# Expert outputs by slot in plain transfers and gathered rows after them, a fifth Toeplitz slot, gate columns without taps

## The chip, the cores and the metric

The kernel runs on one core of a Trainium2 chip. Its five engines have a queue each: TensorE (PE; its weight loads are PEld), VectorE (DVE), ScalarE (ACT), GpSimd (POOL), and SyncE (SP), which only issues transfers. The metric is the device time of one execution in microseconds, as the median of the runs.

## The reference

All inputs are float32. There are three parts in a row, each adding to the residual rows:

```
# 1. mixer: u is (8, 1024, 128)
up = layernorm(u) @ w_in + b_in                      # 128 -> 384 columns
uc = causal depthwise convolution of up, 3 taps sf_w, + sf_b
x0, x1, v = split(uc, 3)
v = v * x1
v = fft_convolution(v, k)[:L] + v * filt_bias        # k from a small sine network, 512 long
x = u + (v * x0) @ w_out + b_out
# 2. experts (16, top 1, capacity 512 tokens each): gate = max softmax(layernorm(x) @ Wg + bg)
x = x + gate * (relu(layernorm(x) @ W1[e] + b1[e]) @ W2[e] + b2[e])     # if the token has a slot
# 3. recurrent block on layernorm(x), 512 wide
x_in, x_skip = silu(. @ W1 + b1), silu(. @ W2 + b2)
z = sigmoid(x_in @ Wz + bz);  h = scan((1 - z) * h + z * (x_in @ Wh + bh))
x = x + (x_skip + h) @ Wo + bo
# 4. experts once more, same weights
```

The kernel computes in products of high and low parts (`PARTS`: high x high, low x high, high x low, three matmuls for one product), for the accuracy of float32.

## The kernel before

The work stands in stages that are separate blocks: all engines finish one before the next begins.

**Tables, then mixer** (`build_mixer`, first block, lines 659 to 1091). A loop over 8 batches b of 1024 rows. VectorE takes statistics of the rows (`sums`, `stats`; the reciprocal root by ten chained small steps, `rsqrt_steps`), VectorE and ScalarE each normalise four of eight tiles (`norm`), TensorE transposes them (`transpose_x`), and ScalarE and VectorE write the high and low parts of the transposed batch (`columns_high`, `columns_low`). `rows_half` (line 783) computes x1 and v for half a batch: for each of four tiles of 128 rows one product with `BR` (the biases at the batch's edge: 35 rows, `BROWS`) and nine with `W` (three taps by three parts, the tap weights multiplied into the weights beforehand). `columns_half` (line 798) computes x0 transposed the same way: nine products of 512 columns per half, three taps by three parts. The product x1 * v goes through four steps per half (ScalarE `first_factor`, VectorE `signal`, ScalarE `signal_high`, VectorE `signal_low`) into `VT`, 16-bit high and low parts. In batches 0 to 3 the filter network runs beside it (`filter_layer` on TensorE, `filter_argument` and at last `filter_rows` on VectorE, `filter_sin` on ScalarE). The SP queue loads the inputs `U` two batches ahead, clears the slot tables (`clear`), and loads the first four Toeplitz slots when the filter is there.

**Toeplitz stage** (second block, lines 1094 to 1146). The convolution as products with Toeplitz matrices, 16 groups of 8 channels. Each group's matrices are loaded into one of four slots (`RING`), and VectorE fills the rest of the 128 partitions by copies (`fill_toeplitz`: one copy, two for the groups that are loaded short). Four fills are made already in the mixer's batches 4 to 7. ScalarE gathers the signal of a group (`VG`) and copies the result out into `Y`, a tile of its own. A slot is loaded anew when its group's products are done.

**Mixer output** (`build_mixer_out`). Per batch: multiply by x0, project, residual, statistics, gate logits, one-hot, slot numbers; the constant rows are added by products with 65 rows (`ROWS3`: three ones at partitions 0, 32, 64). GpSimd sends the rows (132 wide: row, mean, root, gate, token) to their slots by indirect transfers, 8 per batch, at line 391; SP stores the rows by token in `x1`.

**Experts** (`build_experts`, twice). A loop over 16 experts e, software-pipelined by steps. VectorE's `add` (line 1414) multiplies the output by the gate, adds the rows and copies the token numbers; GpSimd then sends 4 tiles of 128 rows of expert e to `out` by token, indirectly (line 1275). `add` waits until the sends of expert e-2 have landed. SP loads the weights of the experts and, in the first call (`ahead`), then the five recurrent weights. In the first call `out` is `x1`.

**Recurrent stage** (`build_recurrent`). 16 chunks c of 512 rows. SP loads `XB` (for the norm) three chunks ahead and `R` (for the residual) from `x1` by plain transfers, and stores the new rows. GpSimd adds scan and skip (`total`, 4 per chunk, line 1613) and sends the rows to the second experts' slots (`Router.pool_send`, 4 per chunk). TensorE, ScalarE and VectorE run a pipeline in which step c works on the gates of chunk c, on the inputs of c+1 and on the output of c-1. The loops over chunks are rolled, the first two and last two (SP: four) are written out.

## Time and profile before

| | us |
|---|---|
| median of 3 runs (1214.04 to 1218.58) | 1217.1 |
| profiled execution | 1214.52 |
| its span, first to last instruction | 1212.7 |

```profile
PE 1031.1 (85%) x6798; PEld 845.5 (70%) x6798; DVE 912.3 (75%) x2601; ACT 687.2 (57%) x1190; POOL 377.9 (31%) x341
```

```profile
PE   3999987777726998299999999999999999439994
PEld 2878877666715776178888888888888888327773
DVE  6676528958836998466788888888988877738994
ACT  1434355437726999265555555555565654129993
POOL 0000000005770666401123222323233332313777
PEclk9999998978757999699999999999999999659998
DMA  5438919954315335200000111111111000242231
```

The first line is the busy time of each engine; in the second block each digit is the busy share in tenths of one of 40 equal slices of the span (30.3 us). PEclk is the granted clock of TensorE, DMA the share of the transfer engines. The mixer lies in slices 1 to 6, the Toeplitz stage to 8, the mixer output to 12, the first experts to 16 or 17, the recurrent stage to 35, the second experts behind it. The dips of TensorE lie at the seams.

### The profile page before, as it was taken

What the parts mean: (1) busy time and instruction counts of PE and PEld (TensorE: products, weight loads), DVE (VectorE), ACT (ScalarE), POOL (GpSimd) and SP (SyncE); (2) the same over time, 40 slices, a digit from 0 to 9 for tenths busy, and PEclk for the clock granted to TensorE, in tenths of its full rate; (3) what the DMA queues carried; (4) which work ended last, traced back from release to release, by engine and by line L of the source; (5) the groups of instructions that cost most, each with busy time, mean ns of one, the idle gap of its engine ahead of it and who ended that gap; (6) DMA issues with size and microseconds to landing.
All of it is one profiled execution on the core that took longest, in us unless ns stands there. A gap on an engine that the chain in (4) does not pass through costs nothing. (4 is left out here: it accounts for less than half of the span.)

```text
span 1212.7 us, 21473 instructions
## 1 busy us (share of the span) xinstructions
PE 1031.1 (85%) x6798; PEld 845.5 (70%) x6798; DVE 912.3 (75%) x2601; ACT 687.2 (57%) x1190; POOL 377.9 (31%) x341
## 2 busy tenths in 40 slices
PE   3999987777726998299999999999999999439994
PEld 2878877666715776178888888888888888327773
DVE  6676528958836998466788888888988877738994
ACT  1434355437726999265555555555565654129993
POOL 0000000005770666401123222323233332313777
PEclk9999998978757999699999999999999999659998
DMA  5438919954315335200000111111111000242231
GB/s 133 107 84 161 189 22 195 177 173 126 100 34 187 116 96 169 69 18 4 15 16 29 31 33 33 33 31 31 31 31 31 21 21 21 65 155 92 86 92 46
DMA packets 117619, 94.11 MB, mean 78 GB/s; under 512 B 8536, under 2 KB 104648, under 8 KB 117570
## 3 DMA queue, kind: packets, MB, share of 16 engines
q1 hardware_dynamic: 108252, 80.45, 26.6%
q0 software_dynamic: 8192, 11.90, 3.1%
q10 hardware_dynamic: 1126, 1.14, 0.3%
q8 instruction: 25, 0.41, 0.2%
q14 instruction: 24, 0.20, 0.1%
HBM read 64.15 MB, written 34.47 MB: 81 GB/s over the span
## 5 line engine op out<-in xcount | busy, mean ns | idle before, releaser
L1613 POOL TENSOR_TENSOR b_sf<-b_h,b_sk 128x512 f32<-128x512 f32 x64 | 88.0, 1375 | 351.8 <-DVE b_h L1852 351.7
L1639 PE MATMUL b_pH<-b_xih,b_Wh_high 128*128 128x512 f32 x256 | 103.6, 405 | 0.0
L1411 DVE TENSOR_TENSOR e_htl<-e_hf,e_hth 128x512 fp32r<-128x512 f32 x128 | 86.3, 690 | 18.4 <-ACT e_hth L1360 18.3
L1639 PE MATMUL b_pZ<-b_xih,b_Wz_high 128*128 128x512 f32 x256 | 99.9, 390 | 0.0
L1639 PE MATMUL b_pH<-b_xih,b_Wh_low 128*128 128x512 f32 x256 | 99.9, 390 | 0.0
L1639 PE MATMUL b_pZ<-b_xih,b_Wz_low 128*128 128x512 f32 x256 | 99.8, 390 | 0.0
L1639 PE MATMUL b_pH<-b_xil,b_Wh_high 128*128 128x512 f32 x256 | 99.7, 389 | 0.0
L1639 PE MATMUL b_pZ<-b_xil,b_Wz_high 128*128 128x512 f32 x256 | 99.7, 389 | 0.0
L1359 ACT ACTIVATE e_hf<-e_pH,cols 128x512 f32<-128x512 f32 x128 | 92.8, 725 | 6.8 <-PE e_pH L1289 6.6
L1275 POOL DMA_INDIRECT out<-e_o,e_token x64 | 78.1, 1220 | 58.2 <-DVE e_o L1421 41.1
L1275 POOL DMA_INDIRECT x<-e_o,e_token x64 | 75.1, 1174 | 61.3 <-DVE e_o L1421 44.5
L1360 ACT ACTIVATE e_hth<-e_pH,cols 128x512 fp32r<-128x512 f32 x128 | 93.3, 729 | 0.0
L1768 ACT ACTIVATE b_z<-b_pZ,b_bz 128x512 f32<-128x512 f32 x64 | 44.2, 690 | 85.0 <-PE b_pZ L1639 79.5
L311 POOL DMA_INDIRECT slots<-b_rows,r_idx x64 | 69.9, 1092 | 63.7 <-DVE r_idx L298 50.3
L1755 ACT ACTIVATE b_sh<-b_sf 128x512 fp32r<-128x512 f32 x64 | 40.1, 626 | 85.3 <-POOL b_sf L1613 85.2
L795 PE MATMUL pV<-W,XNT 128*128 128x256 f32 x576 | 86.4, 296 | 0.0
L795 PEld LDWEIGHTS pV<-W,XNT 128*128 128x128 f32 x576 | 73.2, 192 | 8.7 <-issue 0.9
L391 POOL DMA_INDIRECT slots<-o_rows,o_idx x64 | 62.8, 981 | 49.5 <-DVE o_idx L596 29.9
L371 POOL MEMSET o_ones<- 128x128 bf16 x1 | 0.2, 205 | 243.9 <-POOLq L1094 243.9
L1125 PE MATMUL pY<-VG,toep 128*128 128x64 f16 (+4 forms) x1920 | 58.4, 191 | 20.3 <-issue 14.5
L1125 PEld LDWEIGHTS pY<-VG,toep 128*128 128x128 f16 x1920 | 57.6, 101 | 21.4 <-issue 15.0
L1830 DVE TENSOR_TENSOR b_sl<-b_sf,b_sh 128x512 fp32r<-128x512 f32 x64 | 44.1, 689 | 34.2 <-ACT b_sh L1755 32.8
(304 smaller groups left out, 2905.6 us busy)
## 6 DMA issues: line engine op xcount, KB each, us to landing
toep<-filt_rows SPq DMA_DIRECT2D x8, 1408.0 KB, 10.6
slots<-empty SPq DMA_DIRECT2D x8, 1056.0 KB, 13.9
w1f<-in_L_ffn_W SPq DMA_DIRECT2D x32, 256.0 KB, 3.2
w2f<-in_L_ffn_W SPq DMA_DIRECT2D x32, 256.0 KB, 2.9
e_rows<-slots SPq DMA_DIRECT2D x2, 3696.0 KB, 14.2
toep<-filt_rows SPq DMA_DIRECT2D x8, 736.0 KB, 8.8
U<-in_L_attn_a_u SPq DMA_DIRECT2D x8, 512.0 KB, 4.3
o_rows<-in_L_attn_a_u SPq DMA_DIRECT2D x8, 512.0 KB, 4.5
```

Source lines behind the costliest of these rows:

```text
L311: pool.indirect_dma_start(out=self.slots, out_offset=bass.IndirectOffsetOnAxis(ap=self.idx[:, par, j:j + 1], axis=0), in_=self.R[:, par, j ...
L391: pool.indirect_dma_start(out=slots, out_offset=bass.IndirectOffsetOnAxis(ap=idx[:, N * b + j:N * b + j + 1], axis=0), in_=R[:, N * b + j, ...
L795: last = pe.matmul(to, XNT[:, b % 2, xp, P * j + k:P * j + k + P], W[:, wp, k, D:3 * D], start=False, stop=k == 2 and (xp, wp) == PARTS[-1])
L1125: last = pe.matmul(pY[r][:, c, B * d:], toep[:, r, c, k, x0 - P * d:x0 - P * d + P], VG[:, r, v, c, 0:B * (TB - d)], start=d == 0 and (k, ...
L1275: pool.indirect_dma_start(out=out, out_offset=bass.IndirectOffsetOnAxis(ap=token[:, par, j:j + 1], axis=0), in_=O[:, par, j, :], in_offset ...
L1359: act.activation(HF[:, k, :], pH[k % 2][:], ACT.Relu, bias=bias)
L1360: act.activation(HT[0][:, par, k, :], pH[k % 2][:], ACT.Relu, bias=bias).then_inc(h_high, 1)
L1411: nc.vector.tensor_tensor(HT[1][:, par, k, :], HF[:, k, :], f32(HT[0][:, par, k, :]), ALU.subtract).then_inc(h_low, 1)
L1613: pool.tensor_tensor(SF[:, m, :], H[:, par, m, :], SK[:, par, m, :], ALU.add).then_inc(s_done, 1)
L1639: last = pe.matmul(dst, w[i], x[j], start=start and n == 0, stop=stop and n == len(PARTS) - 1)
L1768: act.activation(Z[:, m, :], pZ[:], ACT.Tanh, scale=0.5, bias=bz2[:, m:m + 1]).then_inc(z_read, 1)
L1830: nc.vector.tensor_tensor(S[1][:, m, :], SF[:, m, :], f32(S[0][:, m, :]), ALU.subtract).then_inc(sl, 1)
```

## The change

There are five parts. (1) The mixer's gate columns are computed without taps: `W` holds the plain weights for x0, so `columns_half` has three products per half; `gate_columns` multiplies by the last tap, and VectorE adds the other two taps from PSUM one batch later (`gate_taps`). (2) `BROWS` becomes 128 and `ROWS3` 128; the further rows are zero. (3) The reciprocal root of the mixer's norm and the low part of the signal move to GpSimd (`root`, `signal_low`), and the order within a batch is changed on TensorE, ScalarE and VectorE. (4) The Toeplitz stage has a fifth slot (`RING = PRE + 1`), five result tiles in PSUM, two early fills and not four; `Y` lies in `VT`'s memory, with the channels in another order. (5) The first experts write their output by slot, one plain store of 256 KB per expert, issued by SP between the loads of the weights; `x1` has 8192 rows by slot ahead of 8192 rows by token (those of tokens without a slot count). A table `place` says for each token which row is its own. The recurrent stage's GpSimd gathers `XB` by it, four indirect transfers per chunk, each ahead of or behind a `total`; SP copies `XB` out to `by_token` and loads `R` from there.

```
-RING = 4
+PRE = 4
+RING = PRE + 1
-BROWS = 35
+EARLY = 2
+BROWS = 128
...
-    ROWS3 = 2 * (P // 4) + 1
+    ROWS3 = P
...
                 def columns_half(b, h):
                     if b:
-                        pe.wait_ge(x0_done, 2 * b + h - 1)
-                    for k in range(3):
-                        for xp, wp in PARTS:
-                            last = pe.matmul(pX0[...], W[:, wp, k, 0:D], XNT[..., FREE * h + k:FREE * h + k + FREE], ...)
+                        pe.wait_ge(x0_taps, 2 * b)
+                    for xp, wp in PARTS:
+                        last = pe.matmul(pX0[...], W[:, wp, 0:D], XNT[..., FREE * h + 2:FREE * h + 2 + FREE], ...)
...
                 for b in range(B):                       # TensorE
                     rows_half(b, 0)
-                    rows_half(b, 1)
                     if b + 1 < B:
                         transpose_x(b + 1)
+                    rows_half(b, 1)
...
+                def gate_taps(b):                        # VectorE
+                    dve.wait_ge(x0_done, 2 * b + 2)
+                    for k in (1, 0):
+                        n = 2 - k
+                        if n == 2:
+                            dve.wait_ge(x0_taps, 2 * b + 1)
+                        at = X0T[:, b * L + n:b * L + L]
+                        nc.vector.scalar_tensor_tensor(at, pX0[:, 0:L - n], sfw[:, 0, k:k + 1], at, ALU.mult, ALU.add
+                                                       ).then_inc(x0_taps, 1)
...
+                def root(b):                             # GpSimd
+                    pool.wait_ge(n_chain, (b + 1) * row_moments_steps(TB))
+                    if b:
+                        pool.wait_ge(xn_ready, 2 * b)
+                    pool.tensor_tensor(sm[:, 1, :], sm[:, 3, :], power[:].broadcast_to([P, TB]), ALU.pow).then_inc(rooted, 1)
+                    pool.wait_ge(rooted, 2 * b + 1)
+                    pool.tensor_tensor(sm[:, 2, :], sm[:, 0, :], sm[:, 1, :], ALU.mult).then_inc(rooted, 1)
+                def signal_low(b, h):
+                    pool.wait_ge(vhi_ready, 2 * b + h + 1)
+                    pool.tensor_tensor(VT[:, HT * h:HT * h + HT, b, 1, :], VV[:], VT[..., b, 0, :], ALU.subtract).then_inc(vlo_ready, 1)
...
                     if b == 3:                           # VectorE, batch b, after norm(b + 1)
                         filter_rows()
+                    if b:
+                        gate_taps(b - 1)
                     signal(b, 0)
+                    if b + 1 < B:
+                        for h in range(2):
+                            columns_low(b + 1, h)
+                    if b + 2 < B:
+                        stats(b + 2, sums(b + 2))
                     signal(b, 1)
+                    if b >= B - EARLY:
+                        fill_toeplitz(dve, b - (B - EARLY))
+                gate_taps(B - 1)
...
             def _(sp):                                   # Toeplitz stage
-                for g in range(RING, NG):
-                    sp.wait_ge(conv_done, g - RING + 1)
+                for g in range(PRE, NG):
+                    if g >= RING:
+                        sp.wait_ge(conv_done, g - RING + 1)
                     load_toeplitz(sp, g)
...
+            def store(e, par):                           # first experts, SP
+                sp.wait_ge(o_ready, e + 3)
+                sp.dma_start(by_slot[:, e], O[:, par]).then_inc(sent[par], 16)
...
             if ahead:
+                with sp.Fori(2, NE // 2) as i:
+                    for par in range(2):
+                        load(2 * i + par, par)
+                        store(2 * i + par - 4, par)
                 ahead.load(sp, ins)
+                for e in range(NE - 4, NE):
+                    store(e, e % 2)
...
+            def copy_out(c, par):                        # recurrent stage, SP
+                sp.wait_ge(x_landed[par], CT * (turn(c, par) + 16))
+                sp.dma_start(one(xin, c), XB[:, par]).then_inc(r_landed[par], 16)
             def step(c, par):
                 if exists(c - 2):
                     store(c - 2, par)
...
+                    residual(c, par)
+                if exists(c + 3):
+                    copy_out(c + 3, 1 - par)
...
+            def gather(c, par, j):                       # recurrent stage, GpSimd
+                at = place[:, CT * c + j:CT * c + j + 1] if isinstance(c, int) else spot[:, par, j:j + 1]
+                pool.indirect_dma_start(out=XB[:, par, j, :], in_=x, in_offset=bass.IndirectOffsetOnAxis(ap=at, axis=0),
+                                        bounds_check=last_row, oob_is_err=False).then_inc(x_landed[par], 16)
...
                 total(c, par, 0)
                 if exists(c - 3):
                     rt.pool_send(pool, c - 3, 1 - par, range(CT // 2, CT))
+                if exists(c + 3):
+                    free(c + 3, 1 - par)
                 for m in range(1, EC):
+                    if exists(c + 3):
+                        gather(c + 3, 1 - par, m - 1)
                     total(c, par, m)
+                if exists(c + 3):
+                    gather(c + 3, 1 - par, EC - 1)
```

## Rows read from the trace of the kernel before

**Rows 1.** windows: stretch, length, busy us (instructions) per engine, clock, DMA share, GB/s

```profile
120.00:140.00 20.00, 20.00 (x121) 16.43 (x121) 12.93 (x40) 8.31 (x18) 0.00 (x0) 1.00 1.19 198
...
200.00:220.00 20.00, 14.81 (x506) 14.55 (x503) 19.50 (x7) 11.59 (x14) 0.00 (x0) 0.90 1.04 193
...
620.00:640.00 20.00, 20.00 (x98) 16.68 (x97) 18.50 (x52) 13.21 (x23) 9.08 (x7) 1.00 0.18 54
```

**Rows 2.** timeline, weight loads: start, us, engine, line, operation, [idle <-releaser]

```profile
68.06 0.18 PEld L792 LDWEIGHTS pV<-BR,IND 35*128 35x128 f32 x1
...
68.37 1.12 PEld L795 LDWEIGHTS pV<-W,XNT 128*128 128x128 f32 x9
...
69.62 0.18 PEld L792 LDWEIGHTS pV<-BR,IND 35*128 35x128 f32 x1
```

**Rows 3.** timeline of TensorE in the mixer output, products of 65 rows

```profile
272.59 0.38 PE L450 MATMUL o_pO<-o_bias,o_ones 65*128 65x512 bf16 x1
...
272.80 1.05 PE L453 MATMUL o_pO<-o_w_out,o_zt 128*128 128x128 f32 x8
```

**Rows 4.** timeline of TensorE, gate columns of a batch and two batch starts

```profile
78.10 4.02 PEld L805 LDWEIGHTS pX<-XNT,W 128*128 128x128 f32 x18
...
136.24 0.38 PE L792 MATMUL pV<-BR,IND 35*128 35x256 f32 x1
...
153.82 0.38 PE L792 MATMUL pV<-BR,IND 35*128 35x256 f32 x1
```

**Rows 5.** one batch of the mixer as a window (columns as in Rows 1)

```profile
101.03:118.58 17.55, 17.55 (x107) 14.53 (x106) 11.83 (x37) 6.76 (x14) 0.00 (x0) 1.00 0.82 166
```

**Rows 6.** groups by shape, mixer, line 955: busy us, mean ns | idle before, releaser

```profile
L955 DVE TENSOR_TENSOR VT<-VV,VT 128x512 f16<-128x512 f32 x16 | 11.0, 686 | 2.8 <-ACT VT L882 2.1
```

**Rows 7.** timeline of VectorE and ScalarE: a pass over 1024 columns, a filter argument

```profile
69.94 0.63 ACT L858 ACTIVATE toep<-toep 64x512 f32<-64x512 f32 x1 [3.06 <-DVE toep L972]
...
251.41 1.28 DVE L527 SCALAR_TENSOR_TENSOR o_zt<-o_pZ,ascale,X0T 128x1024 f32<-128x1024 f32 x1 [0.33 <-PE o_pZ L442]
```

**Rows 8.** timeline of GpSimd and VectorE in a chunk of the recurrent stage

```profile
721.22 1.29 POOL L1613 TENSOR_TENSOR b_sf<-b_h,b_sk 128x512 f32<-128x512 f32 x1 [4.30 <-DVE b_h L1852]
...
721.85 0.75 DVE L289 SCALAR_TENSOR_TENSOR r_lg<-r_lg 128x64 f32<-128x64 f32 x1
...
727.71 0.85 DVE L146 BATCH_NORM_STATS2 b_st<-b_xb 128x6 f32<-128x128 f32 x4
```

**Rows 9.** timeline at the start of the Toeplitz stage

```profile
171.72 7.88 ACT L1135 ACTIVATE VG<-VT 128x512 f16<-128x512 f16 x8 [0.33 <-PEq L655]
...
178.15 52.78 SPq L644 DMA_DIRECT2D toep<-filt_rows  x12
...
184.45 3.09 DVE L651 COPY toep<-toep 32x11264 f16<-32x11264 f16 x1 [15.21 <-DMA toep<-filt_rows]
```

**Rows 10.** groups by line and shape, Toeplitz stage: VectorE's fills

```profile
L653 DVE COPY toep<-toep 64x10240 f16<-64x10240 f16 x12 | 33.6, 2822 | 0.5 <-DMA toep<-filt_rows 0.2
...
L651 DVE COPY toep<-toep 32x11264 f16<-32x11264 f16 x8 | 24.7, 3086 | 16.4 <-DMA toep<-filt_rows 16.2
```

**Rows 11.** line 391: min/median/max ns, first and last start us, indirect sends

```profile
L391 POOL DMA_INDIRECT slots<-o_rows,o_idx x64: 966/971/1133, 282.5 to 363.9; - x64
```

**Rows 12.** timeline from the first experts' end to the recurrent stage

```profile
481.97 0.17 DVE L1418 COPY e_token<-e_rows 128x4 int32<-128x4 int32 x1 [2.69 <-DMA x<-e_o,e_token]
...
491.08 0.17 DVE L1418 COPY e_token<-e_rows 128x4 int32<-128x4 int32 x1 [1.26 <-DMA x<-e_o,e_token]
...
500.33 0.97 POOL L1275 DMA_INDIRECT x<-e_o,e_token  x1 [0.30 <-issue]
...
503.02 0.93 SPq L1577 DMA_DIRECT2D b_xb<-x  x2
...
507.12 0.87 DVE L146 BATCH_NORM_STATS2 b_st<-b_xb 128x6 f32<-128x128 f32 x4 [1.30 <-DMA b_xb<-x]
```

**Rows 13.** DMA issues: sizes and time to landing of a plain store

```profile
out<-b_rows SPq DMA_DIRECT2D x16, 256.0 KB, 3.2
```

More of the change, by code:

```diff
@@ L160, in row_stats_end, with row_moments, row_moments_steps @@
     ch.link(nc.vector.scalar_tensor_tensor(var, mean, -1.0, rstd, ALU.mult, ALU.mult))
+def row_moments(nc, ch, st, sm):
+    ch.wait()
+    minus, total, tmp, var = (sm[:, k, :] for k in range(4))
+    ch.step(nc.vector.tensor_tensor(minus, st[:, :, 1], st[:, :, 4], ALU.add))
+    ch.step(nc.vector.tensor_tensor(tmp, st[:, :, 1], st[:, :, 4], ALU.subtract))
+    ch.link(nc.vector.scalar_tensor_tensor(var, st[:, :, 2], D * EPS, st[:, :, 5], ALU.add, ALU.add))
+    ch.step(nc.vector.tensor_scalar(minus, minus, -0.5, None, ALU.mult))
+    ch.link(nc.vector.scalar_tensor_tensor(tmp, tmp, 0.25, tmp, ALU.mult, ALU.mult))
+    ch.step(nc.vector.scalar_tensor_tensor(var, var, 1.0 / D, tmp, ALU.mult, ALU.add))
+def row_moments_steps(n):
+    return n + 6
 def row_stats_steps(n):
@@ L860, in norm @@
                 def norm(b):
[L861 removed]
+                    act.wait_ge(rooted, 2 * b + 2)
                     if b:
@@ L1109, in _ @@
             def _(dve):
-                for g in range(RING, NG):
+                for g in range(EARLY, NG):
                     fill_toeplitz(dve, g)
@@ L1114, in _, with group @@
             def _(pe):
+                def group(r, n):
+                    pe.wait_ge(vg_ready, n)
+                    pe.wait_ge(toep_ready, n)
+                    pe.wait_ge(y_ready, n)
+                    x0 = FL + HP
+                    for c in range(CH):
+                        for d in range(TB // 2 + 1):
+                            for k, v in PARTS:
+                                last = pe.matmul(pY[r][:, c, B * d:], slots[r][:, c, k, x0 - P * d:x0 - P * d + P],
+                                                 VG[:, r, v, c, 0:B * (TB - d)],
+                                                 start=d == 0 and (k, v) == PARTS[0],
+                                                 stop=d == TB // 2 and (k, v) == PARTS[-1])
+                    last.then_inc(conv_done, 1)
                 pe.sem_inc(y_ready, RING)
@@ L1441, in step @@
                     add(e - 2, par, not isinstance(e, int) or e >= 4)
+            if ahead:
+                nc.vector.scalar_tensor_tensor(keep["place"][:], keep["tables"]["token"][:], float(NE * CAP), keep["place"][:],
+                                               ALU.add, ALU.min)
             dve.wait_ge(first_rows, 16)
@@ L1515, in _, with build_recurrent @@
             nc.vector.tensor_copy(t["tri16"][:], tri[:])
-def build_recurrent(nc, weights, x, out, slots, keep, loads):
+def build_recurrent(nc, weights, x, by_token, out, slots, keep, loads):
     ident, cols = keep["ident"], keep["cols"]
@@ L1894, in _ @@
             dve.wait_ge(weights.low, 5)
-            chunks(dve, step)
+            chunks(dve, step, last=4)
             low_sum(NC - 1, EC - 1)
```

254 lines of the change are left out of this document (151 added, 103 removed).

## The prediction

> **What bounds the kernel now.** I read the windows over the span first, then the timelines at the seams of the stages, then the waits, and last the chain. The chain followed back from the last instruction reaches only to the second experts (1076 us), so it says nothing of the stages that change. The kernel is a row of stages that don't overlap, and each has its own bound. Mixer (0 to 171 us): TensorE is busy without a gap at full clock, VectorE 12.9 of 20 us [rows 1]. Toeplitz stage (to 250): VectorE 19.5 of 20 us and the DMA share over 1, TensorE waits [rows 1]. Mixer output (to 366): GpSimd issues 64 indirect sends without a pause from 282.5 to 363.9 us, 1.29 us each, behind a start of 32 us [rows 11]. First experts (to 503): the sends run on after the computing [rows 12]. Recurrent stage (to 1040): TensorE 20.00 of 20 us [rows 1]. Second experts: their steps are not edited.
>
> **Mixer: 35 rows become 128.** Each of the 8 row tiles of a batch is one product with BR (35 rows) and nine with W (128 rows). The tile takes 69.62 - 68.06 = 1.56 us. Inside it nine loads take 1.12 us, which is (1.12 - 0.18) / 8 = 0.1175 us from start to start, but 0.31 us pass from the load of BR to the first of W, and about as much on the way back [rows 2]. Ten products at the even pitch are 1.175 us, so 0.385 us of the tile are the two changes of the row count. With 65 rows there is no such gap: the next product starts 0.21 us after one of 512 columns, its streaming time at 2.4 GHz [rows 3]. So I take it that the gap comes from the small row count and goes with BROWS=128, while ROWS3 from 65 to 128 brings nothing. 64 tiles by 0.385 = 24.6 us. Bounds: 0 (the gap stays) to 24.6.
>
> **Mixer: gate columns without taps.** 18 products of 512 columns become 6 per batch. 18 loads span 4.02 us, (4.02 - 0.18) / 17 = 0.226 us each [rows 4]; 12 fewer are 2.71 us, over 8 batches 21.7 us. In exchange VectorE gets two passes over 1023 and 1022 columns from PSUM; the nearest row is 128x1024 from PSUM with one SBUF operand, 1.28 us [rows 7]. Signal-low leaves VectorE for GpSimd (two of 0.686 us [rows 6]), the ten steps of the root and the one after it leave too. VectorE's batch: 11.83 us less the fill of 2.82 (moved to the last two batches) less 1.37 plus 2.56 = 10.2 us, with the root steps not even counted off [rows 5, 6, 10]. TensorE's batch: 153.82 - 136.24 = 17.58 us [rows 4], less 3.08 and 2.71 = 11.8 us. TensorE still bounds it, 1.6 us or more above VectorE, where no filter layer is in the batch. With one, VectorE has at least the 3.1 us that ScalarE waits for [rows 7], about 3.5, on top: 13.7 us at most. So in four batches (three arguments, then the filter rows) I give back 1 us each: +4 us. The taps of the last batch run behind the last fill and hold the stage's end by +2 us (2.56 less what TensorE's short last columns give). Sum of the mixer: -24.6 - 21.7 + 4 + 2 = -40.3 us.
>
> **What GpSimd gets.** Two subtractions per batch (128x512; its addition of that size takes 1.29 us [rows 8]), a power and a product on 8 columns. No row shows a power; from below it is a small VectorE step (0.2 us, as the steps of the old chain), from above a full addition of 1.3 us. I take 0.6: about 4 us of 11.8, hidden behind the rows of the next half; if it took 1.3 the norm two batches on is still ready before its transposes. What is exposed is the lock between the two engines: a VectorE step with two SBUF operands took 0.75 us, not 0.2, while GpSimd added [rows 8]. That is up to one such stall per batch on VectorE, inside its spare time. The Trainium skill, "SBUF — State Buffer", Who interferes with whom, has this as an exclusive lock, and a copy in a 2-port mode would hold GpSimd as long: the two fills of 2.82 us would then each hold one subtraction by as much. By that the sum would be 1 to 3 us less good; I leave it in the range.
>
> **Toeplitz stage: a fifth slot.** Only two fills are made early now, so two of 2.82 us move into this stage; but VectorE sits there for 12.7 us before its first fill (171.72 to 184.45), the landing of a load that was issued at 178.15, after the first group [rows 9]. The fifth slot is free at once, so the load lands 6.3 us after the stage's start, not 12.7, and the two fills lie in that wait. The rest is VectorE's 12 x 2.82 + 8 x 3.09 = 58.6 us [rows 10], the same as before. The gain is at most 6.4 us; the transfers are as full as VectorE [rows 1], so I take 4.5. Bounds: 0 to 6.4, and below zero (-3) if the wider strides of the ScalarE gathers cost time: five of them are now ahead of the first result. The clearings of the slots stand in the same queue ahead of it (share 1.19 of the transfers at 120 to 140 us [rows 1]); they start earlier too, with the batch that releases them, and should end near the new start. If they run over it, this gain is what goes.
>
> **Mixer output:** the sends stay, at the same pace behind the same start: 0 (bounds +1, -2).
>
> **First experts' end.** Before: VectorE waits 2.69 us for a send at 481.97 and 1.26 at 491.08, GpSimd issues its last send at 500.33, the next stage begins at 503.02 [rows 12]. Without sends the last add starts at 491.08 - 2.69 - 1.26 = 487.1, takes 1.1, its plain store of 256 KB lands in 3.2 us [rows 13]: 491.5, and the next stage begins near 492: -11.0 us. In steady state ScalarE bounds the experts, so the dropped token copies (0.17 us) give nothing. On the SP queue the store of expert e-4 stands before the load of W1 of e+1 and delays it by some 3 us; it is needed a whole step later: 0. The five recurrent weights stand behind store 11 and ahead of store 12; at worst +1.
>
> **Recurrent stage.** Its first rows came 4.1 us after the start (503.02 to 507.12). Now four indirect gathers are issued 1.28 us apart (0.97 and 0.30 of issue [rows 12]) and land some 2.4 us after the last: 6.6 us, +2.5. The second chunk's rows land 5.1 us after the first chunk's, behind the first chunk's own steps. Then 64 gathers in all: four are 5.1 us per chunk of some 32 ((1040 - 515) / 16), and GpSimd is busy 9.08 of 20 us where it is fullest [rows 1]; each gather stands between two additions that wait for VectorE's scans, and delays none. The last gather of a chunk is issued by 722.7 and its statistics begin at 727.71 [rows 8]: 2.6 us to spare. One copy of four elements on VectorE, 0.15 us, hidden by 1.5 us of idle per 20 [rows 1]. Body 0 (bounds 0 to +3), tail 0. Boundary and start together: -11.0 + 2.5 = -8.5 us.
>
> **Sum.** -40.3 - 4.5 - 8.5 = -53.3 us. The profiled execution took 1214.5 us (span 1212.7), so 1161.2; it lies 2.6 below the median of the runs shown, 1217.1, so 1163.8: I say 1164.
>
> **Rivals.**
> 1. The edit doesn't do what it says: the gap of 0.31 us isn't the row count but the opening of an accumulation group. For it: both gaps sit at such an opening. Against: the products of 65 rows open groups too, without a gap. 24.6 us of gain are lost, but TensorE at 14.9 us then covers the filter batches (3 back): 1164 + 21.6 = 1186.
> 2. The chain over four engines (ScalarE x1, VectorE product, ScalarE high, GpSimd low, then root and norm) bounds the batch, not TensorE. For it: GpSimd's price is open and its lock is real. 2 us per batch by 8: 1180.
> 3. The change gains more: VectorE's cover in the filter batches is complete (-4), Toeplitz -6.4 in full, the first experts shed waits earlier in the stage (-3): 1155 or less.
> 4. Slower than before: the gathers read scattered rows from DRAM and land late, each chunk's statistics wait, and the wait passes through VectorE to the gates and TensorE. It costs landing - 2.4 - 2.6 - VectorE's idle (some 2.5 per chunk). To cancel 53 us it must cost 3.3 per chunk, so the point is a landing of 10.8 us; at 12 us the time is 1164 + 16 x 4.5 = 1236. Against: the sends, the same size, land within 2.7 us [rows 12].
>
> **How the numbers follow.** Forecast 0.57 (own range 1155 to 1173), rival 1 0.12, rival 2 0.18, rival 3 0.09, rival 4 0.04, mostly past its point. The range 1151 to 1189 leaves out rival 4, the deep part of rival 3 and cases in which 1 and 2 fall together. Half a per cent (6 us) is what a measurement can tell: faster 0.96, same 0.01, slower 0.03.
>
> **What would show it.** Loads of BR and W at one pitch of 0.117 us, a tile of 1.17; batches 4 to 6 of about 11.8 us; the Toeplitz stage starting near 131 and lasting near 74 us; its first fill of a loaded slot about 6 us after the start; the next stage after the first experts starting 11 us closer to their last product; the first statistics there 6.6 us after its start; TensorE still 20 of 20 us in the recurrent body. Batches at 14 to 15 us with TensorE gapless mean rival 1; with gaps in TensorE, rival 2; VectorE waiting for gathers in the body, rival 4.

## The result and the profile after

The changed kernel takes 1168.6 us (median of 4 runs, 1167.2 to 1169.4) against 1217.3 us (1214.0 to 1218.6): a ratio of 0.9602, 95% interval 0.9581 to 0.9623. The forecast was 1164 us. Its profiled execution spans 1166.8 us (before: 1212.7), so the sum of the stages below is -45.9 us where the prediction's sum was -53.3; the medians differ by 48.7.

The seams are the first rows of each stage in the timelines: ScalarE's first gather of the signal, TensorE's first transpose of the mixer output, the first load of rows of either experts, and VectorE's first step of the recurrent stage. Times in us:

| stage | before | after | difference | forecast |
|---|---|---|---|---|
| mixer | 171.72 | 131.95 | -39.8 | -40.3 |
| Toeplitz stage | 78.6 | 76.6 | -2.0 | -4.5 |
| mixer output | 116.2 | 117.6 | +1.4 | 0 |
| first experts | 136.6 | 124.6 | -12.0 | -11.0 |
| recurrent stage | 573.3 | 581.4 | +8.1 | +2.5 |
| second experts | 136.3 | 134.7 | -1.6 | 0 |

By the page's line of busy times TensorE has 988.1 us, 43 less than before, VectorE 912.8 us, as much as before, and GpSimd 409.1 us, 31 more.

Timeline of the weight loads, one row tile of the mixer (start, us, engine, line, operation; a name with x9 is nine loads). It answers [rows 2]:

```profile
61.31 0.19 PEld L848 LDWEIGHTS pV<-BR,IND 128*128 128x128 f32 x1
61.43 1.12 PEld L851 LDWEIGHTS pV<-W,XNT 128*128 128x128 f32 x9
62.49 0.19 PEld L848 LDWEIGHTS pV<-BR,IND 128*128 128x128 f32 x1
```

The load of BR is 0.12 us ahead of the first of W, no longer 0.31 us, and a tile takes 62.49 - 61.31 = 1.18 us instead of 1.56. Timeline of TensorE, gate columns of batches 5 and 6, against [rows 4]:

```profile
102.09 1.55 PE L861 MATMUL pX<-XNT,W 128*128 128x512 f32 x6
...
113.79 1.56 PE L861 MATMUL pX<-XNT,W 128*128 128x512 f32 x6
```

Six products per batch, and a batch is 11.70 us (forecast 11.8, before 17.58). Timeline of all engines from the mixer's last half to the first loaded fill, against [rows 9]:

```profile
124.57 1.55 PE L861 MATMUL pX<-XNT,W 128*128 128x512 f32 x6
...
126.13 2.82 DVE L673 COPY toep<-toep 64x10240 f16<-64x10240 f16 x1
...
126.84 3.13 POOL L810 TENSOR_TENSOR VT<-VV,VT 128x512 f16<-128x512 f32 x1 [3.53 <-ACT VT L939]
...
128.98 2.60 DVE L1017 SCALAR_TENSOR_TENSOR X0T<-pX,sfw,X0T 128x1023 f32<-128x1023 f32 x2
...
131.95 10.06 ACT L1209 ACTIVATE VG<-VT 128x512 f16<-128x512 f16 x10 [3.37 <-PEq L675]
...
138.31 3.09 DVE L671 COPY toep<-toep 32x11264 f16<-32x11264 f16 x1 [0.77 <-DMA toep<-filt_rows]
```

Two things are to be seen. The stage begins 131.95 - 126.12 = 5.8 us behind TensorE's last gate column (124.57 + 1.55; before, 171.72 - (166.33 + 4.33) = 1.1 us), because VectorE first fills a slot and then makes two passes over the taps. And GpSimd's subtraction beside the fill took 3.13 us instead of 1.17. The first loaded fill starts 6.4 us after the stage (before 12.7), as forecast.

Timelines of batches 3 and 4 in the mixer, around TensorE's only real wait from batch 1 on:

```profile
67.29 1.94 DVE L995 TENSOR_SCALAR XN<-U,sm 128x128 f32<-128x128 f32 x4 [1.43 <-POOL sm L806]
...
80.13 1.64 POOL L804 TENSOR_TENSOR sm<-sm,power 128x8 f32<-128x8 f32 x1 [1.83 <-DVE sm L174]
...
82.08 1.94 DVE L995 TENSOR_SCALAR XN<-U,sm 128x128 f32<-128x128 f32 x4 [1.43 <-POOL sm L806]
...
83.02 1.65 ACT L922 ACTIVATE XN<-U,sm 128x128 f32<-128x128 f32 x4
...
84.72 1.09 PE L836 MATMUL pT<-ident,XN 128*128 128x128 f32 x8 [1.72 <-ACT XN L922]
```

GpSimd's power takes 1.64 us, and VectorE's norm waits 1.43 us for it, in batch 3 (at 67.29 us) and again in batch 4 (at 82.08 us). TensorE stands for 1.72 us, but for ScalarE's half of the norm, and that half has no wait of its own ahead of it: it follows ScalarE's gate columns, and these follow VectorE's signal product. What reaches TensorE is therefore how late VectorE comes out of batch 3; e12 below bears this out.

Waits in the Toeplitz stage (waited for: total us, times, longest):

```profile
DVE toep L671 <- DMA toep<-filt_rows: 3.4, 5, 1.0
...
DVE toep L673 <- DMA toep<-filt_rows: 2.9, 2, 2.6
```

Timeline at the start of the recurrent stage, against [rows 8, 12]:

```profile
450.68 0.17 DVE L1957 TENSOR_SCALAR b_bz<-cols 128x4 f32<-128x4 f32 x1 [1.85 <-PEq L1282]
...
451.61 2.71 POOL L1743 DMA_INDIRECT b_xb<-x,place  x1 [127.11 <-issue]
...
457.24 0.99 POOL L1743 DMA_INDIRECT b_xb<-x,place  x1 [0.30 <-issue]
...
459.82 0.29 DVE L148 BATCH_NORM_STATS2 b_st<-b_xb 128x6 f32<-128x128 f32 x1 [6.41 <-DMA b_xb<-x,place]
```

The first statistics come 459.82 - 450.68 = 9.1 us after the start; it was 4.0, and I had forecast 6.6. The last of the four issues starts 2.6 us ahead of them, as forecast; but the first issue begins 0.9 us into the stage and takes 2.71 us, not 0.97 us.

Timeline of TensorE, first product of pZ and first product of the last chunk's output in the recurrent body:

```profile
476.45 0.39 PE L1795 MATMUL b_pZ<-b_xih,b_Wz_high 128*128 128x512 f32 x1
...
992.20 0.47 PE L1795 MATMUL b_pY<-b_sh,b_Wo_high 128*128 128x512 f32 x1
```

Between these two lie 515.75 us; before, the same two were at 523.63 and 1036.71, 513.08 us apart: +2.7. In e8, the same kernel once more, they are 517.31 us apart (476.52 and 993.83 us): +4.2.

### The profile page after: what moved, and what is told of

The parts are those of the page before. It is cut to its first block and busy times, and to the rows that moved or that the text cites. A ratio compares the mean times of both kernels' runs of the same rounds, so it can differ in the third digit from the quotient of the medians.

```text
span 1166.8 us, 21208 instructions
## 1 busy us (share of the span) xinstructions
PE 988.1 (85%) x6702; PEld 822.7 (71%) x6702; DVE 912.8 (78%) x2512; ACT 687.7 (59%) x1190; POOL 409.1 (35%) x374
## 3 DMA queue, kind: packets, MB, share of 16 engines
q0 software_dynamic: 8192, 12.71, 3.8%
q10 hardware_dynamic: 1228, 1.19, 0.3%
## 5 line engine op out<-in xcount | busy, mean ns | idle before, releaser
L1370 POOL DMA_INDIRECT out<-e_o,e_token x64 | 74.9, 1171 | 60.0 <-DVE e_o L1517 43.8
L1743 POOL DMA_INDIRECT b_xb<-x,place x32 | 35.3, 1103 | 154.5 <-issue 131.4
L409 POOL DMA_INDIRECT slots<-o_rows,place x64 | 62.9, 982 | 50.6 <-DVE place L614 31.0
L851 PE MATMUL pV<-W,XNT 128*128 128x256 f32 x576 | 78.1, 285 | 0.0
L1904 ACT ACTIVATE b_xf<-b_pU,cols 128x512 f32<-128x512 f32 x64 | 43.6, 682 | 33.4 <-PE b_pU L1795 33.3
```

The source lines that it names most:

```text
L409: pool.indirect_dma_start(out=slots, out_offset=bass.IndirectOffsetOnAxis(ap=idx[:, N * b + j:N * b + j + 1], axis=0), in_=R[:, N * b + j, ...
L851: last = pe.matmul(to, XNT[:, b % 2, xp, P * j + k:P * j + k + P], W[:, wp, D + TC * k:D + TC * k + TC], start=False, stop=k == 2 and (xp, ...
L1370: pool.indirect_dma_start(out=out, out_offset=bass.IndirectOffsetOnAxis(ap=token[:, par, j:j + 1], axis=0), in_=O[:, par, j, :], in_offset ...
```

## Experiments

Twelve runs, each timed beside the kernel before on its chip: medians of 4 or 5 executions, and a single one for e11. "After" is the changed kernel.

| run | median us | ratio to before (95%) |
|---|---|---|
| e1 after, 35 rows | 1191.2 | 0.979 (0.977 to 0.982) |
| e2 after, 65 rows | 1171.7 | 0.963 (0.961 to 0.965) |
| e3 before, 128 rows | 1191.5 | 0.980 (0.977 to 0.982) |
| e4 after, no power | 1166.0 | 0.958 (0.956 to 0.960) |
| e5 after, by token | 1173.8 | 0.965 (0.963 to 0.967) |
| e6 after, four slots | 1176.1 | 0.966 (0.964 to 0.968) |
| e7 after, last columns inside | 1169.4 | 0.962 (0.960 to 0.964) |
| e8 after again | 1170.4 | 0.964 (0.961 to 0.966) |
| e9 after, filter rows later | 1174.5 | 0.966 (0.964 to 0.969) |
| e10 e9 and e7 | 1173.8 | 0.965 (0.963 to 0.968) |
| e11 after, light loads | 1166.8 | one execution |
| e12 after, statistics first, and e7 | 1165.0 | 0.958 (0.956 to 0.960) |

**Is the gap the row count?** e1, e2 and e3:

```diff
-BROWS = 128     # e1: 35, e2: 65, in the changed kernel
+BROWS = 35
```
```diff
-BROWS = 35      # e3: in the kernel before
+BROWS = 128
```

In e3 two small scratch views also move back, behind the longer rows.

> The changed kernel with BROWS = 35 again, nothing else. My theory (the gap belongs to the change of the row count between the product with BR and those with W): each of the 64 row tiles takes 0.385 us more, 24.6 us of TensorE time; the stalls of TensorE in the early batches (periods 12.9, 13.0 and 13.7 us against 11.7 in the changed kernel, 4.5 us in all) vanish under the longer batches, so about +20 us: 1189 us (1185 to 1193), batches 4 to 6 at 14.8 us. Rival 1 (the gap is the opening of an accumulation group, and something else in the mixer took it away): no change, 1168.6 us, the loads at an even pitch of 0.117 us still.

> The changed kernel with BROWS = 65. If the gap goes at once above 64 rows, as the 65-row products of the mixer output suggest: no change, 1168.6 us within 2 us, even pitch of the loads. If the gap comes with any difference in the row count between neighbouring products: as with 35 rows, some 1189 us. If it shrinks with the rows in between: 1172 to 1182 us.

> The kernel before with BROWS = 128 and nothing else of the change (two small scratch views lie further back). My term: 64 tiles by 0.385 = -24.6 us, TensorE's batch 17.58 - 3.08 = 14.5 us. VectorE's own batch of 11.8 us stays under it, but with a filter layer it has 15.3 us, which gives back up to 0.8 us in each of four batches: 1217.3 - 24.6 + 0 to 3.2 = 1193 to 1196 us. If most of the mixer's gain came from the dropped taps and this edit brought less than its term: 1200 us or more.

e1, timeline of the weight loads:

```profile
61.84 0.18 PEld L848 LDWEIGHTS pV<-BR,IND 35*128 35x128 f32 x1
62.15 1.12 PEld L851 LDWEIGHTS pV<-W,XNT 128*128 128x128 f32 x9
```

The gap is back: 0.31 us ahead of W, a tile of 1.57 us, batches of 14.9 us (102.53 to 117.41 us between two starts of the gate columns), and +22.6 us in the median. I had expected +20, as I took the 12.9 us of the early batches for waiting that would vanish. They are 15.8 us here, without any wait of TensorE: what vanishes is the wait of batch 4 alone. In e3, timeline of TensorE:

```profile
99.77 4.47 PE L806 MATMUL pX<-XNT,W 128*128 128x512 f32 x18
...
114.25 4.48 PE L806 MATMUL pX<-XNT,W 128*128 128x512 f32 x18
```

Batches of 14.48 us where 14.5 were expected, and 1191.5 against 1216.4 us, -24.9 for a term of -24.6: nothing was given back, and the run lies below its expectation of 1193 to 1196. In batches 1 to 3 the distance is 15.7 us, not VectorE's 15.3: TensorE's own filter layer is the 1.2 us more, and before the change it was there too. Rival 1 is out: an accumulation group opens 64 times in all of these kernels.

e2, timelines of the weight loads and of TensorE in batch 4:

```profile
61.57 0.19 PEld L848 LDWEIGHTS pV<-BR,IND 65*128 65x128 f32 x1
61.69 1.13 PEld L851 LDWEIGHTS pV<-W,XNT 128*128 128x128 f32 x9
...
85.75 1.09 PE L836 MATMUL pT<-ident,XN 128*128 128x128 f32 x8 [2.46 <-ACT XN L922]
```

With 65 rows the pitch is that of 128 (0.12 us ahead of W, a tile of 1.18): the gap is there with 35 rows and gone with 65; row counts in between weren't run. Still e2 took 3.1 us more than expected (1.3 us more than e8, the changed kernel run again). Most of that isn't the rows: TensorE waited 2.46 us in batch 4, not 1.72, and the windows behind the wait (columns: stretch, length, busy us of PE, PEld, DVE, ACT, POOL, granted clock, DMA share, GB/s) show the clock:

```profile
84.00:86.00 2.00, 0.25 (x2) 0.25 (x3) 2.00 (x5) 2.00 (x6) 0.19 (x1) 1.00 1.07 194
86.00:88.00 2.00, 2.00 (x15) 2.00 (x14) 1.97 (x3) 1.27 (x3) 0.00 (x0) 0.71 0.45 122
88.00:90.00 2.00, 2.00 (x12) 2.00 (x11) 2.00 (x7) 0.63 (x1) 1.11 (x1) 0.50 1.13 289
```

From 86 to 90 us the granted clock is 0.71 and 0.50 (0.50 is 1.2 GHz), behind a stretch in which TensorE was busy 0.25 of 2 us. Batch 4 took 15.93 us instead of 13.65 us.

**Is GpSimd's power hidden?** e4 leaves out the root of the variance:

```diff
-pool.tensor_tensor(sm[:, 1, :], sm[:, 3, :], power[:].broadcast_to([P, TB]), ALU.pow).then_inc(rooted, 1)
+pool.tensor_tensor(sm[:, 1, :], sm[:, 3, :], power[:].broadcast_to([P, TB]), ALU.mult).then_inc(rooted, 1)
```

> The changed kernel with GpSimd's power (1.63 us on 128x8) turned into a product of the same tiles (near 0.2 us); the root of the variance is left out. If the power holds the norm and through it TensorE (rival 2 in one batch: TensorE waits 1.72 us at 83.0 us for the transposes of batch 5): 1.4 us less on the chain to the norm, the wait goes, and perhaps a little of batches 1 and 2: 1165.5 to 1167.5 us. If VectorE's own work with the filter rows is the cause and GpSimd's part is hidden: 1168.6 us, the wait still there.

Timelines of GpSimd and of TensorE in batch 4:

```profile
77.23 0.20 POOL L804 TENSOR_TENSOR sm<-sm,power 128x8 f32<-128x8 f32 x1 [1.83 <-DVE sm L174]
...
82.57 1.04 PE L836 MATMUL pT<-ident,XN 128*128 128x128 f32 x8
```

A product of that shape takes 0.20 us. TensorE's wait for the transposes is gone (no number in brackets), batch 4 is 11.70 us, and the kernel 2.6 us faster than the first measurement of the changed one, 4.5 than the second (e8). So the power wasn't hidden: rival 2 was partly true, at one place. The edit takes away two things at once. VectorE's norm no longer waits, and it takes 1.11 us in every batch; in the changed kernel it takes 1.94 to 1.97 us from batch 2 on, beside GpSimd's subtraction.

**What do the by-slot rows bring?** e5 takes back this whole part (the experts' stores, the gathers, `by_token`) and keeps the mixer and the Toeplitz stage as changed:

```diff
-sp.dma_start(by_slot[:, ...], O[:, par])                 # first experts, plain
-pool.indirect_dma_start(out=XB[:, par, j, :], in_=x, in_offset=... place ...)
+pool.indirect_dma_start(out=out, out_offset=... token ..., in_=O[:, par, j, :])
+sp.dma_start(XB[:, par], xin[c])                         # recurrent stage, plain
```

> The changed kernel with the mixer and the Toeplitz stage as changed, but the first experts' rows sent to their tokens and loaded plainly, as before. By my forecast this part brought -11.0 + 2.5 = -8.5 us, so 1168.6 + 8.5 = 1177 us. By the trace of the changed kernel it brought less: -12.0 us in the first experts, +5.1 at the start of the recurrent stage (first statistics 9.1 us after it instead of 4.0), +2.7 in its body, +0.3 at the seam behind, together -3.8 us: 1172.4 us. If the part brings nothing or costs: 1168.6 us or less.

1173.8 us: the part brings 3.4 to 5.2 us (e8, first measurement), not 8.5. By the seams of e5 the first experts take 137.8 us (after: 124.6) and the recurrent stage 573.0 (after: 581.4). The two products of the body are at 482.92 and 995.93 us in e5: 513.0 us, as before. So the 2.7 us of the body (4.2 in e8) belong to the gathers and what comes with them. In the body of the changed kernel TensorE waits six times, 1.7 us in all (2.9 in e8), for VectorE's low part of the transposed rows; before it was twice, 0.4 us. Windows between the two products (stretch, length, busy us of PE, PEld, DVE, ACT, POOL, clock, DMA share, GB/s), e5 and then the changed kernel:

```profile
482.92:995.93 513.01, 510.75 (x2482) 420.99 (x2480) 422.48 (x1290) 291.28 (x494) 143.52 (x114) 1.00 0.09 25
```

```profile
476.45:992.20 515.75, 512.47 (x2482) 420.83 (x2480) 425.81 (x1300) 291.28 (x494) 201.12 (x166) 1.00 0.11 32
```

VectorE has 3.3 us more to do, and 4.9 in e8 (427.38). Ten steps are new, the copies of four elements into `spot`: 1.7 us. The rest are short steps of the statistics that take longer: the first one took 1.35 us instead of 0.60 in 8 of 14 chunks (e5: in 6), and in e8 another took 0.46 instead of 0.17 six times. The long ones at 648 us (e8) and 695 us (before) stand beside an addition of GpSimd. So VectorE's time grew about as the body did; that the one gives the other is argued, no run takes out the copy alone.

**What does the fifth slot bring?** e6 goes back to four slots and four early fills:

```diff
-RING = PRE + 1
-EARLY = 2
+RING = PRE
+EARLY = 4
...
```

> The changed kernel with four Toeplitz slots and four early fills again, as before. By my forecast the fifth slot brought 4.5 us: 1173 us. By the trace the stage went from 78.6 to 76.5 us, so +2.0 us, and the two fills of 2.82 us that return to the mixer's batches 4 and 5 find VectorE with some 2 us of idle there: another 0 to 3 us. 1170.6 to 1173.6 us. If the fifth slot bought nothing that four early fills didn't: 1168.6 us.

1176.1 us, 5.6 to 7.5 more, above every expectation. The Toeplitz stage takes 79.5 us, 2.9 more than in the changed kernel's first execution and 4.2 more than in its second (75.3, e8). The mixer ends 3.3 us later, but only a third of that is the fills. TensorE's wait of 2.51 us in batch 4, with a granted clock of 0.50 behind it, ends at 85.50 us, and the first early fill starts at 94.12 us; e2, with the same wait and clock and no fill before batch 6, ends its mixer at 134.59 us, 0.7 us ahead of e6. What the fills add are batches 5 and 6 of 11.95 and 12.57 us instead of 11.71 and 11.70: 1.1 us. The second of them falls on GpSimd's power at 105.69 us, which takes 3.42 us instead of 1.63; VectorE's norm waits for it, and TensorE 0.64 us for the norm. So the slot is worth most in its own stage, and about 1 us in the mixer.

e11 asks what is left there. It cuts the four long loads; a quarter of the rows of their groups is left out:

```diff
-r, n, w = g % RING, *((QP, TW + HP + QP) if short(g) else (HP, TW + HP))
+r, n, w = g % RING, *((QP, TW + HP + QP) if g >= PRE else (HP, TW + HP))
```

> The changed kernel with the four long Toeplitz loads (1408 KB each) cut to the length of the short ones (736 KB), VectorE's fills as they were; a quarter of the rows of these four groups is left out. If the transfers hold VectorE up behind its first loaded fill (it waited 5.6 us in the stage after that one): the waits shrink to under 2 us and the stage goes from 76.5 us to 71 to 73 us. If VectorE's own 64.2 us and the order of the slots give the stage: less than 1 us of change.

Waits of VectorE in its Toeplitz stage, all there are for loads:

```profile
DVE toep L671 <- DMA toep<-filt_rows: 2.1, 2, 1.6
```

2.1 us instead of 6.3, and the stage takes 72.2 us instead of 76.6 (75.3 in e8), in one execution. With the slot free at once, the transfers are the next to be late.

**The mixer's tail.** e7 puts the last batch's gate columns between its halves and the early fills where VectorE stood idle for 3.7 and 4.0 us:

```diff
 # TensorE and ScalarE, b == B - 1: columns_half / gate_columns ahead of the second half
 # VectorE
+                    if b >= B - EARLY:
+                        fill_toeplitz(dve, b - (B - EARLY))
+                    if b == B - 1:
+                        gate_taps(b)
                     signal(b, 1)
-                    if b >= B - EARLY:
-                        fill_toeplitz(dve, b - (B - EARLY))
-                gate_taps(B - 1)
```

> The changed kernel with the last batch's gate columns between its two halves of rows, its taps ahead of the last signal product, and each of the two early fills ahead of the batch's last signal product, where VectorE stood idle for 3.7 and 4.0 us. The stage's end hangs now on fill (to 128.95 us) and two taps (to 131.58 us) behind the last rows; with this it hangs on ScalarE, VectorE, ScalarE and GpSimd behind the last rows at 126.7 us: 129.9 us. Theory (the tail of the mixer cost 4.7 us, not 2): -1.7 us, 1167 us. Rival (TensorE waits for the taps of batch 6 before the columns, and loses what the tail gains): 1168.6 us.

Timeline of e7:

```profile
132.92 2.06 ACT L1218 ACTIVATE VG<-VT 128x512 f16<-128x512 f16 x2 [1.64 <-PEq L675]
```

From batch 5's columns to the stage's start are 132.92 - 104.50 = 28.4 us (after: 131.95 - 102.09 = 29.9): the tail gives 1.4 us, TensorE's new wait of 0.45 us ahead of the last columns included. Yet the kernel isn't faster than the changed one: in this execution batch 4 had the longer wait (2.49 us) and a clock of 0.62 and 0.53 behind it. That is not the edit, as the changed kernel itself shows when run again:

> The changed kernel itself once more, as the neighbour of the next two on the same chip: 1168.6 us (1167 to 1171). If a stall of TensorE in batch 4 of the mixer is followed by a lower granted clock in some executions and not in others (it was in three of the kernels run so far), single executions should lie in two groups some 2.5 us apart.

1168.8 to 1172.4 us; five executions are too few to tell groups. The profiled one has the wait of 2.49 us. In windows, the clock behind it:

```profile
84.00:88.00 4.00, 2.32 (x20) 2.33 (x21) 3.96 (x8) 3.20 (x8) 0.11 (x1) 1.00 0.63 138
88.00:92.00 4.00, 4.00 (x33) 3.91 (x32) 3.57 (x17) 1.09 (x2) 1.35 (x2) 1.00 1.13 235
```

It did not fall here, and batch 4 took 14.46 us. Of six profiled executions with 2.5 to 2.6 us of standing (e2, e6, e7, e8, e9, e10) five show a clock of 0.50 to 0.78 in the next stretches and 15.9 to 16.1 us for batch 4; the three with 1.7 us (the changed kernel, e5, e11) and the two with none (e4, e12) show 1.00.

Whether it is 1.7 or 2.5 us goes with a meeting in batch 1. Timelines of VectorE's norm and GpSimd's subtraction, in the changed kernel's first execution and then in e8:

```profile
39.43 1.11 DVE L995 TENSOR_SCALAR XN<-U,sm 128x128 f32<-128x128 f32 x4
40.24 1.33 POOL L810 TENSOR_TENSOR VT<-VV,VT 128x512 f16<-128x512 f32 x1 [0.85 <-ACT VT L939]
```

```profile
39.59 2.05 DVE L995 TENSOR_SCALAR XN<-U,sm 128x128 f32<-128x128 f32 x4
40.40 1.17 POOL L810 TENSOR_TENSOR VT<-VV,VT 128x512 f16<-128x512 f32 x1 [0.84 <-ACT VT L939]
```

The two meet at the norm's last tile. In the first execution the subtraction is 0.16 us longer than elsewhere, in the second the norm is 0.94 us longer, and VectorE comes some 0.8 us later in all that follows. This norm took 1.11 to 1.12 us in the three profiled executions with a wait of 1.7 us, and 1.97 to 2.05 us in the six with 2.5 us. Nine of nine is strong evidence, though no run sets the order on purpose.

**Where does batch 4's wait come from?** e9 moves 3.3 us of filter rows on VectorE behind the statistics, so that the root runs under them; e10 is e9 with e7's edit:

```diff
                     if b == 3:
-                        filter_rows()
+                        filter_decay()        # the operation that reads PSUM
...
                         stats(b + 2, sums(b + 2))
+                    if b == 3:
+                        filter_rows()         # the rest
```

> The changed kernel with VectorE's filter rows in two parts: the one operation that reads PSUM where it was, the rest (3.3 us) behind the statistics of batch 5 and ahead of the last signal product of batch 3, so that GpSimd's root of batch 5 runs under it. Theory (TensorE's wait of 1.7 to 2.5 us in batch 4 is VectorE's norm coming late: 3.3 us of filter rows, and behind them 1.43 us of waiting for GpSimd's power): the wait goes, and with it the dip of the granted clock; 1.7 to 4 us less, 1165 to 1167 us, and a narrow spread. Rival (the wait is given by VectorE's work as a whole in batches 3 and 4): less than 1 us.

> The edit of the run before this one together with that of e7 (last batch's columns inside, early fills where VectorE stood idle). If e7's tail gained 1.4 us and only the longer stall in batch 4 hid it: 1.4 us less than the run before, 1163.5 to 1165.5 us, the Toeplitz stage starting at 128 to 129 us. If moving the columns is worth nothing: the same as the run before.

Timeline of TensorE in e9:

```profile
85.96 1.97 PE L836 MATMUL pT<-ident,XN 128*128 128x128 f32 x8 [2.58 <-ACT XN L922]
```

My theory missed. VectorE no longer waits for the root of batch 5, but its signal product, ahead of which the rows now stand, comes at 81.22 us (after: 79.97); ScalarE's copies, gate columns and norm follow it, and TensorE stands for 2.58 us instead of 1.72. The rival of that run holds: VectorE had no idle time there to move work into. e10 confirms the tail (28.4 us again), but its Toeplitz stage is 78.9 us. In both runs the filter rows are stored 8 us later (at 81 instead of 73 us); the clearings of the slot tables stand behind the loads in the queue, are issued until 129 us and take some 14 us each to land, so they run into the next stage, the risk that the prediction had named. The first loaded fill starts 9.7 us after the stage in e9 and 12.0 us in e10, instead of 6.4.

What can be taken out is the waiting. e12 computes the statistics of batch b+2 ahead of the low columns of batch b+1, so that GpSimd's root runs under VectorE's next steps, and has e7's edit:

```diff
+                    if b != 3 and b + 2 < B:
+                        stats(b + 2, sums(b + 2))
                     if b + 1 < B:
                         for h in range(2):
                             columns_low(b + 1, h)
-                    if b + 2 < B:
+                    if b == 3:
                         stats(b + 2, sums(b + 2))
```

> The changed kernel with e7's edit (last batch's columns inside, early fills where VectorE stood idle), and the statistics of batch b+2 ahead of the low columns of batch b+1 in every batch but b = 3, so that GpSimd's root (1.84 us) runs under them. Theory (VectorE is full in the filter batches, and each wait of up to 1.43 us for the root is work that it lacks in batch 3): batch 3 begins on VectorE 1.4 us earlier, TensorE's wait of 1.7 to 2.5 us in batch 4 shrinks under 0.7 us, no lower granted clock behind it, and the tail gives 1.44 us (batch 5's columns to the first gather of the Toeplitz stage 28.4 us instead of 29.9, as in e7): the stage begins at 128.5 to 129.5 us, 1164.5 to 1167 us in all. Rival (as in e9: only the sum of VectorE's work counts, a wait moved comes back elsewhere): the wait in batch 4 stays, 1169 us.

Timelines of TensorE, VectorE and ScalarE in e12:

```profile
77.13 1.55 PE L861 MATMUL pX<-XNT,W 128*128 128x512 f32 x6
...
79.84 1.94 DVE L1003 TENSOR_SCALAR XN<-U,sm 128x128 f32<-128x128 f32 x4 [1.19 <-POOL sm L806]
...
88.83 1.55 PE L861 MATMUL pX<-XNT,W 128*128 128x512 f32 x6
...
128.93 10.08 ACT L1220 ACTIVATE VG<-VT 128x512 f16<-128x512 f16 x10 [1.64 <-PEq L675]
```

Batch 4 is 11.70 us with no wait ahead of the transposes, the Toeplitz stage begins at 128.93 us, and the kernel takes 1165.0 us: 3.6 to 5.4 less than the changed kernel. Its ratio to before, 0.9578 (0.9561 to 0.9596), still overlaps the 0.9581 to 0.9623 of the changed kernel's first measurement, but not the second (0.9612 to 0.9658), and the mixer's end 3.0 to 4.0 us earlier says the same. In batch 4 VectorE still waits 1.19 us for the root and its norm still takes 1.94 us, and TensorE doesn't stand. In batches 2 and 3 the norm starts without a wait (at 52.71 and 65.63 us) and takes 1.11 us. It was the waits and the long norms of these two batches that TensorE had paid for.

## Why the prediction held, and where it missed

The time fell in the likeliest case's own range; 4.6 us of the forecast gain are missing. The two large terms hold; most of the small ones were mis-sized, and two things called hidden were not. By the prediction's steps:

- **35 rows become 128 (-24.6):** held. Pitch, tile and batch are as forecast, e3 has -24.9, e1 +22.6. Rival 1 is out.
- **Gate columns without taps (-21.7):** held at its place, 14.5 us per batch in e3 and 11.7 after.
- **The filter batches (+4):** half the size, and not the reason: the mixer's -39.8 leaves +1.8 for them. VectorE bounds none of the three batches behind a filter layer: from gate columns to gate columns (37.98, 50.87, 63.79, 76.73 us) they are 12.9 us long, TensorE's 11.7 and its own filter layer, which was in the time before too. Instead one wait of 1.7 us (2.5 in six of nine profiled executions that have it) falls in batch 4.
- **The mixer's end (+2):** mis-sized. The stage begins 5.8 us behind the last gate columns instead of 1.1, +4.7. I had named the fill of 2.82 us ahead of the two tap passes and not priced it; and I took TensorE's shorter columns off the passes, although they were already in the 21.7 us.
- **GpSimd's power (0.6 us, bounds 0.2 and 1.3, hidden):** wrong in size and in kind. It takes 1.64 us, outside my bounds, since I had taken a full addition of 512 columns for the upper end. And "the norm is still ready before its transposes" forgot that VectorE queues the norm ahead of its other work: what it waits for the root in batches 2 and 3, where the filter leaves it nothing to spare, comes out in batch 4 (e4, e12). This is rival 2, in one batch instead of eight.
- **GpSimd's lock:** seen. The subtraction beside a fill took 3.13 us against 1.17. The Trainium skill's rule of the exclusive lock ("SBUF — State Buffer", Who interferes with whom) agrees with this row: the subtraction ends 1.0 us behind the fill. That one cost nothing, since the taps end later (131.58 us) than the subtraction (129.97). But "inside its spare time" failed for VectorE's norm: 1.94 us beside a subtraction against 1.11 us in e4, in batches without spare time, and the meeting in batch 1 is worth 0.8 us of TensorE's wait (e8), and in five of six such executions the lower clock with it.
- **Toeplitz stage (-4.5):** -2.0 in the profiled pair (-3.2 in e8). The first loaded fill came 6.4 us after the start, as said. Wrong is the step "the two fills lie in that wait, the rest is VectorE's 58.6 us": behind the first loaded fill VectorE waits 5.6 us more for loads (e11). What I hadn't credited to the slot, the mixer without two fills, is worth 1.1 us (e6).
- **Mixer output (0):** +1.4 in the profile, but not of the change: the first send comes 33.5 us after the stage's start, and 33.6 in e3, where this stage is as before; the profiled execution of before had 32.2.
- **First experts' end (-11.0):** -12.0, and all of it at the end, as said: ScalarE's 15th output comes 115.0 us after the first load (before 115.3), the 16th 118.4 instead of 122.8. The wait for a send at 481.97 us had made TensorE stand for 3.42 us, until 484.43 us, and from 484 to 487 us its granted clock was 0.50; both are gone. The clock was not in my sum, and a wait of VectorE for a store (2.73 us, at 444.70 us) wasn't either, so that the near hit is in part luck.
- **Recurrent start (+2.5):** +5.1. The 2.6 us are the first gather: it starts 0.9 us after the stage and takes 2.71 us. (By its own terms the forecast was 3 x 1.28 + 2.4 = 6.2 us, not 6.6.) Why the first takes longer than its followers (1.00) is open; GpSimd had been idle for 127 us, but a send after 31 us of idle time took only 1.19 us. A gather issued earlier, to see whether it takes the delay on itself, wasn't tried.
- **Recurrent body (0, bound +3):** +2.7, and +4.2 in e8, past the bound. Rows land in time. The step that failed is "one copy of four elements, hidden by 1.5 us of idle per 20": VectorE has 3.3 to 4.9 us more to do, about half of it or less in these copies, and TensorE waits for its low part of the transposed rows.
- **Second experts (0):** -1.6, and 134.7 to 136.3 us in the profiled executions of all these kernels, which share this stage; not of the change.
- **Rival 4** is out: the rows land 2.6 us after the last issue, and VectorE waits for no gather but the first. Rival 3 is out as well: most of what missed was cost.

Sum of the misses: the end of the mixer +2.7, filter batches -2, Toeplitz +2.5, experts -1, recurrent stage +5.6, and +1.4 and -1.6 that aren't the change's: 7.6 us by these rounded numbers, where the two sums differ by 7.4.

## What to carry to other kernels

Before two engines share a chain, ask not only whether the step taken away is hidden, but where the engine that waits for it stands in its own queue: a wait of 1.4 us in front of an engine that is full is passed on to the bounding engine later, and the same wait in front of one with time to spare costs nothing (e12). Put independent work of the waiting engine between what it hands over and what it takes back; moving work without removing the wait gains nothing (e9). Before you put a difference between two runs down to the edit, see whether it starts ahead of the edit in time: two thirds of what e6 lost in the mixer came before its first early fill. And when a stage's last engine finishes, list everything that still stands in the other queues: the fill ahead of the taps cost more here than the taps' own estimate.

## What the runs showed of the hardware

- A product of 35 rows between products of 128 rows costs 0.19 us on the way in and as much back (0.31 against 0.12 us from load to load); one of 65 rows costs nothing.
- GpSimd's power over 128x8 takes 1.64 us, its product of the same tiles 0.20 us. Beside a fill of VectorE (2.82 us) the power took 3.42 us (e6) and the subtraction 3.13 instead of 1.17 us.
- VectorE's norm of four 128x128 tiles took 1.11 us alone and 1.94 to 2.05 us when it met GpSimd's subtraction; which of the two was held changed from execution to execution of one kernel.
- Behind 2.5 us of standing the granted clock fell to 0.50 to 0.78 for some 2 to 4 us in five of six executions, in one not; behind 1.7 us it stayed at 1.00 (three of three). The fall cost about 1.5 us more (batch 4 of 15.9 to 16.1 us against 14.46).
- The first indirect gather after a long idle time took 2.71 us to issue, the later ones 1.00 with 0.30 between, as an indirect send does (0.97 and 0.30, [rows 12]); the first send after 31 us of idle time took 1.19 us.
